# A graph and mixture layer on one Trainium2 core: the linear attention placed in the second graph convolution, with the zero fill in smaller pieces

## The chip, the cores and the metric

The kernel runs on one core of a Trainium2 chip. Times are microseconds of device time of that core, each the median of several runs. Engines are TensorE (PE, with its weight loads as PEld), VectorE (DVE), ScalarE (ACT), GpSimd (POOL) and SyncE (SP), which issues most of the DMAs. Each engine works through its own instructions in order and waits on semaphores; that order is written out by hand in this kernel.

## The reference, cut to what matters

```python
xn = layernorm(x)                                   # x: 3125 nodes x 256
# two graph convolutions over 50,000 edges and self loops
h   = relu(conv(xn, W1) + b1)                       # 256 -> 128
gnn = conv(h, W2) + b2                              # 128 -> 256
# linear attention, 4 heads of 32, 4 memory keys and values
q, k, v = split(rmsnorm(xn) * g_pre @ w_qkv)
q = softmax(q, over the 32 of a head) * 32 ** -0.5
k = softmax(concat(mem_k, k), over nodes)
ctx = k^T v                                         # 32 x 32 a head
mix = rmsnorm((q ctx) @ w_out + b_out) * g_out
x = x + gnn + mix + xn
x = x + xn2 + experts(xn2)                          # xn2 = layernorm(x); 8 experts, the top 2 of each row
```

conv(h, W) is a sum over the edges of h[src] * norm, then the matrix; norm is the product of the inverse square roots of the two degrees.

## The kernel before, in words

The 3,125 nodes lie as 25 tiles of 125 (SLOTS = 25, PT = 125), in five blocks of five tiles (C = 5, W = 5). The edges are laid out on 1,024 steps of 128 edges, cut into eight chunks of 128 steps (CH = 8). For each chunk the kernel builds a table of edge counts (`counts`, 128 x 128 x 125 in fp16) and multiplies it with the node features; two buffers hold tables, so six of the eight are stored to HBM (`kept`) and loaded back for the second convolution.

Building: VectorE writes a one-hot tile (`hot_unit`, L726) for a unit of 8 steps, TensorE multiplies it (`build`, L1255, two halves of four matmuls a unit), ScalarE casts the result into `counts` (`take_counts`, L1596). There are 16 units in a chunk (UNITS). Summing: `add_sum` (L1339) makes one of 125 matmuls of a chunk, in three groups that lie in PSUM banks of their own; when a group ends, ScalarE copies half (`sums_high`, L1658), VectorE adds the other half (`sums_add`, L895), ScalarE scales to the high fp16 part and VectorE takes the low part (`sums_low`, L901). The first matmul of a group waits until VectorE has added the same group of the chunk before (L1344). `merge` and `new_hs` (L1354, L907) put the chunks of layer 1 together and make the hidden state.

Order in time:

1. Edges and x are loaded; `q_spread` lays the edges out; layer norm; the degrees (`degrees`, L1217).
2. Projections (L1268 to L1279): a slot of TensorE transposes a tile of xn and multiplies it with W1 and w_qkv together (`transposes`, `project`). From tile FIRST = 9 each slot also builds a unit of the first chunk. VectorE writes the hot tiles there (L786) and works off each block in `block_done` (L751): the scaling of h, the query maximum and subtraction, the maximum of the keys over the block, and the maximum of |h|. `q_softmax_end` (L742) ends the query softmax; ScalarE takes its exponentials (L1592).
3. Attention (L804 to L886 on VectorE, L1288 to L1333 on TensorE, L1621 to L1656 on ScalarE): the maximum of the keys over all nodes, brought to one row by a transpose and spread by a matmul with `kmax_mat`; subtraction and exponential of the keys; the scale of h for its two fp16 parts (`make_scales`, `spread_scales`, `hs_high`, `hs_low`); the context as 25 matmuls and one for the memory (L1301, L1303); its turn (L1305) and product with w_out (`wmix`, L1307); the router's transposes (L1319); then seven groups of up to four tiles: transposes of q (`q_transposes`, L1315), a copy by ScalarE (`qT`, L1647), the product with `wmix` (L1332), the bias by VectorE (L881), squares by ScalarE (`squares`, L1641). TensorE starts the loop of layer 1 when all seven are taken (L1368).
4. Layer 1 (L1369 to L1389): seven iterations; iteration k builds chunk k + 1 and sums chunk k, interleaved by a due time (L1375). The sums read `hs2`, and so wait for `hs_low`. Then the last chunk with the merges.
5. Layer 2, chunks 0 to 4 (L1470 to L1472): `second_sums` alone on TensorE. VectorE scales the attention's rows, adds them to `acc` and adds b2 in between (`scale_mix`, `add_mix`, `add_b2`, L765 to L782, called in L1038 to L1044).
6. Layer 2, chunks 5 to 7, with the merges, the router, the scatter of rows to the experts (POOL), then the experts over 32 tiles and the gather.

SP's queue (L494 to L578): the loads; the zero fill of `expert_slots` in nine DMAs (L535), after x is in; then six spills of tables, each when its chunk's casts are done (L540 to L542); the reloads; the experts' weights. POOL waits for the mixed rows, then for the fill (L602, L604), before its first scatter. A cast into a buffer waits for the spill of the chunk two back (L1601).

Of the kernel before, what the change touches and what calls it, by code (L numbers as in the profile page):

```python
# [5 lines left out]
ALU = mybir.AluOpType  # L6
# [44 lines left out]
SKIP = 8191  # L51
assert SKIP >= 2 * NODES
# [51 lines left out]
def gps_layer(nc, x, src, dst, gnn_w1, gnn_b1, gnn_w2, gnn_b2, w_qkv, mem_kv, w_out, b_out, g_out,  # L104
              g_pre, router_w, moe_w1, moe_b1, moe_w2, moe_b2, out):
    ctx = ExitStack()
    with ctx:
# [18 lines left out]
        places = sb("places", [P, STEPS // PAIR, 2, PAIR], BF16)  # L126
        brow, key = places[:, :, 0, :], places[:, :, 1, :]
# [15 lines left out]
        eb1 = sb("eb1", [P, 2 * EXPERTS], F32)  # L143

# [15 lines left out]
        with ExitStack() as st:  # L160
# [27 lines left out]
            bout_all = early("bout_all", [P, DIM], F32)  # L188
# [5 lines left out]
            mem_v = early("mem_v", [P, MEM], F32)  # L194
            mem_k = early("mem_k", [P, MEM], F32)
            memkT = early("memkT", [MEM, P], F32)
            memvT = early("memvT", [MEM, P + 1], F32)
            kmax_of = early("kmax_of", [P, C, HID], F32)
            kmax = early("kmax", [P, HID], F32)
            kmax_col = early("kmax_col", [P, 2], F32)  # L200
            kmax_mat = early("kmax_mat", [P, P], F32)
            qred = early("qred", [P, SLOTS * HEADS], F32)
            ctx_sb = early("ctx_sb", [P, P + 1], F32)
            ctx_m = early("ctx_m", [P, P], F32)
            ctxT = early("ctxT", [P, P], F32)
            wmix = early("wmix", [P, DIM], F32)
            zinv = early("zinv", [P, 1], F32)
            zeros = early("zeros", [P, 136], F32)
            wout = early("wout", [P, DIM], F32)
            qT = early("qT", [P, 2, 4 * PT], F32)  # L210
# [29 lines left out]
        with ExitStack() as st:  # L240
            part2 = sb("part2", [P, 2, CH, W * HID], F16, st)
            post = sb("post", [P, W * HID], F32, st)
            aggT = sb("aggT", [P, W, P], F32, st)
            sum_both = sb("sum_both", [P, 2, 2 * HID], F32, st)
            hs2 = sb("hs2", [P, SLOTS, 2, HID], F16, st)
            hot = sb("hot", [P, 2, UNIT // PAIR, 2, P, PAIR], BF16, st)
# [105 lines left out]
        attention_pe = sem("attention_pe")  # L352
        attention_dve = sem("attention_dve")
# [6 lines left out]
        norm_ok = sem("norm_ok")  # L360
# [111 lines left out]

        x_v = x.rearrange("(c p m) f -> p c (m f)", p=PT, m=W)
# [21 lines left out]
        def _(sp):  # L495
# [15 lines left out]
            for lo, hi in ((0, 112), (112, PT)):  # L511
# [6 lines left out]
                (wout[:, :], w_out),  # L518
# [3 lines left out]
                (bout_all[:, :], b_out.rearrange("(a f) -> a f", a=1).to_broadcast([P, DIM])),  # L522
# [8 lines left out]
            assert len(loads) == 14  # L531
# [3 lines left out]
            for e in range(EXPERTS + 1):  # L535
                size = REGION if e < EXPERTS else SLOT
                run = 136
                sp.dma_start(slots[REGION * e:REGION * e + size, :].rearrange("(p s) f -> p (s f)", p=P).rearrange("p (a b) -> p a b", b=run),
                             zeros[:, 0:run].unsqueeze(1).to_broadcast([P, size * ROW // P // run, run])).then_inc(zeroed, 16)
# [39 lines left out]
        IN_W = 16 * 14  # L579
# [4 lines left out]
        def _(pool):  # L584
# [19 lines left out]
            pool.wait_ge(zeroed, 16 * (EXPERTS + 1))  # L604
# [30 lines left out]
        def _(v):  # L635
# [88 lines left out]
            v.reciprocal(dinv[0:PT, :], small[0:PT, 1, :]).then_inc(dinv_ok, 1)  # L724

# [11 lines left out]
            def q_block(c):  # L737

                sl = slice(W * c, W * c + W)
                return qv[:, sl], qr[:, sl], qr[:, sl].unsqueeze(3).to_broadcast([PT, W, HEADS, HEAD_DIM])  # L740
# [45 lines left out]
            for unit in range(UNITS + 2):  # L786
# [4 lines left out]
                if n == FIRST + 1:  # L791
                    block_done(0)
# [1038 lines left out]
```

## Time and profile before

| | us |
|---|---|
| median of 3 runs | 712.48 (711.29 to 712.53) |
| span of the profiled execution | 707.9 |
| its own time: the span, and what lies around it | 707.9, and about 4.6 by the median |
| busy on TensorE, VectorE, ScalarE, GpSimd | 568.2, 500.1, 357.9, 135.8 |
| DMA moved | 121.16 MB |

Start times in rows are counted from the span's first instruction. A row of the timeline or of the chain begins with start and length. In groups of instructions the busy time is followed by the mean of one in ns, then by the idle time in front of it and what ended it. In windows, each engine's busy time stands with its count, then PEclk, the granted TensorE clock as a share of full speed, the busy share of the DMA engines and GB/s. L12 is line 12 of the kernel before.

### The profile page before, as it was taken

Reading aid. Unit: us, or ns where it says so; the run is one execution under the profiler, and the core shown is the slowest. Engines: PE = TensorE matmul, PEld = TensorE weight load, DVE = VectorE, ACT = ScalarE, POOL = GpSimd, SP = SyncE. Lnnn points to the kernel's source line nnn. Section 1 sums busy time; section 2 is a strip of 40 time slices with the busy share of each in tenths; the row PEclk is TensorE's granted clock in tenths of the full one; section 3 lists DMA queues with packets and bytes.
Section 4 is the critical chain, followed back from the end, with each engine's and each line's share of the span. In section 5 each row is a group of like instructions: output and inputs, shape, how many; then the busy total and the mean of one; then the engine's idle time right before and its main releaser. Section 6 shows DMA issues by size and latency. Waiting matters only on the chain.

```text
span 707.9 us, 13494 instructions
## 1 busy us (share of the span) xinstructions
PE 568.2 (80%) x4972; PEld 502.0 (71%) x4972; DVE 500.1 (71%) x1127; ACT 357.9 (51%) x648; POOL 135.8 (19%) x132
## 2 busy tenths in 40 slices
PE   0979983597999999999999999978667879999500
PEld 0235442477999999997899999967556779999500
DVE  6792988737999999995656654434753898888534
ACT  0024864468777777771211124144426758999300
POOL 2000000000000000000000000237437477666500
PEclk9999997689999999999999999999975999999855
DMA  7999999900423554100047675443453255554098
GB/s 184 245 284 283 283 282 282 321 0 2 200 118 150 233 234 175 60 1 2 1 161 305 260 317 208 171 153 95 135 173 105 76 171 174 159 153 135 15 253 289
DMA packets 80157, 121.16 MB, mean 171 GB/s; under 512 B 8573, under 2 KB 68770, under 8 KB 78429
## 3 DMA queue, kind: packets, MB, share of 16 engines
q1 hardware_dynamic: 70621, 107.03, 49.5%
q0 software_dynamic: 9472, 13.27, 5.8%
q8 instruction: 41, 0.67, 0.4%
q14 instruction: 23, 0.19, 0.1%
HBM read 50.00 MB, written 72.21 MB: 173 GB/s over the span
## 4 chain that ended last, share of the span: by engine, by line
PE 62%; DVE 21%; DMA 6%; ACT 6%; issue 3%; SPq 1%; POOL 0%; ACTq 0%; POOLq 0%; DVEq 0%
PE psB L1349 22%; DVE hot L731 7%; PE psB L1548 6%; PE psC L1570 4%; PE psC L1252 4%; DMA back<-expert_out 3%; PE psC L1349 3%; PE psA L1264 3%; PE psD L1264 3%; DMA acc<-in_x_dram 3%; PE psD L1411 2%; PE psD L1570 2%; PE psA L1531 2%; ACT counts L1603 1%; PE psD L1362 1%
## 5 line engine op out<-in xcount | busy, mean ns | idle before, releaser
L1349 PE MATMUL psB<-hs,counts 125*128 125x256 f16 x1600 | 211.0, 274 | 0.0
L1349 PEld LDWEIGHTS psB<-hs,counts 125*128 125x128 f16 x1600 | 172.6, 140 | 0.9
L731 DVE TENSOR_TENSOR hot<-iota_j,places 128x2048 bf16<-128x2048 bf16 x128 | 154.9, 1223 | 19.2 <-PE psA L1264 11.7
L614 POOL DMA_INDIRECT expert_slots<-rows,place x50 | 66.4, 1327 | 76.7 <-issue 44.0
L603 POOL IOTA row_of<- 128x25 f32 x1 | 0.2, 238 | 418.0 <-DVE acc L781 418.0
L1603 ACT CAST counts<-psA 128x1000 f16<-128x1000 f32 x64 | 63.3, 989 | 15.2 <-PE psA L1264 15.2
L1603 ACT CAST counts<-psD 128x1000 f16<-128x1000 f32 x64 | 63.6, 994 | 12.5 <-PE psD L1264 12.4
L1264 PE MATMUL psA<-hot 128*128 128x125 bf16 x512 | 49.5, 220 | 12.9 <-DVE hot L731 7.1
L1548 PE MATMUL psB<-xT_hi,w_now 128*128 128x256 f32 x256 | 49.9, 297 | 6.0 <-ACT w_now L1789 3.0
L1264 PEld LDWEIGHTS psA<-hot 128*128 128x128 bf16 x512 | 38.1, 98 | 22.8 <-DVE hot L731 12.4
L1349 PE MATMUL psC<-hs,counts 125*128 125x256 f16 x400 | 53.5, 275 | 0.0
L1252 PE MATMUL psC<-wcat,xnT 128*125 128x512 f32 x100 | 51.4, 639 | 1.8 <-ACT xnT L1590 1.8
L1264 PE MATMUL psD<-hot 128*128 128x125 bf16 x512 | 49.8, 221 | 0.9 <-DVE hot L731 0.9
L1663 ACT COPY sum_both<-psB 128x256 f32<-128x256 f32 x32 | 12.0, 374 | 66.9 <-PE psB L1349 66.9
L1264 PEld LDWEIGHTS psD<-hot 128*128 128x128 bf16 x512 | 39.8, 99 | 7.9 <-issue 3.3
L1349 PEld LDWEIGHTS psC<-hs,counts 125*128 125x128 f16 x400 | 44.0, 141 | 0.3
L1548 PEld LDWEIGHTS psB<-xT_hi,w_now 128*128 128x128 f32 x256 | 38.2, 196 | 7.1 <-ACT w_now L1789 3.8
L899 DVE TENSOR_TENSOR sum_both<-psB,sum_both 128x256 f32<-128x256 f32 x32 | 13.5, 421 | 38.9 <-ACT sum_both L1663 38.8
L625 POOL DMA_INDIRECT expert_out<-y_first,to_row x34 | 35.0, 1028 | 23.9 <-DVE y_first L1181 17.2
L1789 ACT CAST w_now<-w_split 128x1024 fp32r x32 | 33.7, 1052 | 2.7 <-issue 1.6
L1665 ACT ACTIVATE part<-sum_both 128x256 f16<-128x256 f32 (+1 forms) x48 | 18.3, 381 | 33.0 <-DVE sum_both L899 33.0
L1167 DVE TENSOR_TENSOR h_lo<-g_sb,h_hi 128x512 fp32r<-128x512 f32 x32 | 22.2, 694 | 17.4 <-ACT h_hi L1802 17.4
(316 smaller groups left out, 1043.8 us busy)
## 6 DMA issues: line engine op xcount, KB each, us to landing
expert_slots<-zeros SPq DMA_DIRECT2D x8, 3536.0 KB, 30.1
kept_counts<-counts SPq DMA_DIRECT2D x6, 4000.0 KB, 12.6
counts<-kept_counts SPq DMA_DIRECT2D x6, 4000.0 KB, 12.6
xs<-expert_slots SPq DMA_DIRECT2D x32, 272.0 KB, 2.9
back<-expert_out SPq DMA_DIRECT2D x5, 1120.0 KB
w_raw<-in_L_ffn_w_dram SPq DMA_DIRECT2D x2, 2048.0 KB, 9.3
acc<-in_x_dram SPq DMA_DIRECT2D x1, 2800.0 KB
out_dram<-acc SPq DMA_DIRECT2D x5, 560.0 KB
```

Of the source, the lines that this page charges most:

```text
L614: pool.indirect_dma_start(slots[:, :], bass.IndirectOffsetOnAxis(place[0:PT, j, n:n + 1], 0), rows[0:PT, c, d, :], None).then_inc(spread[s ...
L625: pool.indirect_dma_start(expert_out[:, :], bass.IndirectOffsetOnAxis(to_row[:, t % Y_BUFS, q:q + 1], 0), y_of(t)[:, q, :], None, bounds_c ...
L731: v.tensor_tensor(hot[:, slot].rearrange("p g w n s -> p (g w) n s"), iota_j[:, :, :].unsqueeze(1).to_broadcast([P, 2 * pairs, P, PAIR]), ...
L1167: v.tensor_tensor(h_lo[:, n % 2], g_sb[:, n % 2], h_hi[:, n % 2].bitcast(F32), ALU.subtract).then_inc(hidden_low_ok, 1)
L1252: m = pe.matmul(psC[0:PT, 512 * (n % 2):512 * (n % 2) + 512], xnT[:, n % 2, k, :], wcat[:, k, :], start=(k == 0), stop=(k == 1))
L1264: m = pe.matmul(ps[:, bank + KEYS * q:bank + KEYS * q + KEYS], hot[:, slot, pair, 0, :, s], hot[:, slot, pair, 1, 0:KEYS, s], start=True, ...
L1349: m = pe.matmul(sum_bank(g, d), counts5[0:PT, buf, a, d, :], hs2[0:PT, a, :, :].rearrange("p q f -> p (q f)"), start=first, stop=last, ski ...
L1548: m = pe.matmul(psB[:, at:at + SLOT], w1_now[:, n % 2, 1 - a, k, P * h:P * h + P], (xT_hi, xT_lo)[b][:, n % 2, k, :], start=(i == 0 and k ...
L1570: m = pe.matmul(o, (h_hi, h_lo)[a][:, t % 2, k, P * q:P * q + P], (w2_hi, w2_lo)[b][:, bass.ds(e, 1), k, :].rearrange("p a f -> p (a f)"), ...
L1603: act.copy(counts[:, k % BUFFERS, UNIT * u:UNIT * u + UNIT, :].rearrange("p (h s) j -> p h (s j)", h=2), (psA, psD)[unit % 2][:, :].rearra ...
L1665: act.activation(sum_part(0, chunk, g), sum_place(nth, g), ACT.Copy, scale=1.0 / P).then_inc(sums_high_ok, 1)
L1789: act.copy(w1_now[:, n % 2], w1_split[:, :, bass.ds(e, 1), :, :].rearrange("p s a k f -> p s (a k) f")).then_inc(w1_now_ok, 1)
```

## The change

The attention leaves the place ahead of layer 1. Query and key work leaves `block_done`; each is done later in larger instructions: queries in two parts of 13 and 12 tiles, the keys' maximum and subtraction in one instruction each. The maximum of the keys stands among the merges of layer 1, the rest in chunks 0 to 3 of layer 2. The scales of layer 1 are made during the first iteration's builds, whose first six halves run without sums. The buffers of the attention lie where others are dead by then: in the place of `places`, of `post` and of `hot`; w_out and b_out are loaded when the last unit is built. The router's transposes stand in `degrees`. The zero fill is cut into 17 pieces of 1,664 rows (the last of 256): eleven ahead of the first spill, one behind each spill.

```diff
+ZERO_RUN = 136
+ZERO_ROWS = REGION // 2
+ZERO_PIECES = [(n, min(ZERO_ROWS, EXPERTS * REGION + SLOT - n)) for n in range(0, EXPERTS * REGION + SLOT, ZERO_ROWS)]
...
+        def mix_bank(pair):
+            return (psA[:, 0:512], psA[:, 512:1024], psD[:, 0:512])[pair % 3]
...
-            for e in range(EXPERTS + 1):
...
+            for piece in range(len(ZERO_PIECES) - SPILLED):
+                clear(piece)
             for k in range(SPILLED):
                 sp.wait_ge(counts_ok, UNITS * (k + 1))
                 sp.dma_start(kept[k], counts[:, k % BUFFERS].rearrange("p s j -> p (s j)")).then_inc(kept_ok[k], 16)
+                clear(len(ZERO_PIECES) - SPILLED + k)
+            sp.wait_ge(built, 2 * UNITS * CH)
+            sp.dma_start(wout[:, :], w_out).then_inc(in_late, 16)
+            sp.dma_start(bout_all[:, :], b_out.rearrange("(a f) -> a f", a=1).to_broadcast([P, DIM])).then_inc(in_late, 16)
```

VectorE, projections, scales and layer 1:

```diff
             def block_done(c):
-                v.wait_ge(projected_qkv_ok, W * c + W)
+                v.wait_ge(projected_h_ok, W * c + W)
                 h = hs[0:PT, W * c:W * c + W, :]
                 v.tensor_tensor(h, h, dinv[...], ALU.mult).then_inc(hs_ok, 1)
-                st.did(v.tensor_reduce(r, q, AX.X, ALU.max))
-                st.wait()
-                v.tensor_tensor(q, q, rb, ALU.subtract).then_inc(q_sub, 1)
-                st.did(v.tensor_reduce(kmax_of[0:PT, c, :], qkv[...], AX.X, ALU.max))
                 v.wait_ge(hs_ok, c + 1)
                 st.did(v.tensor_reduce(hs_max[0:PT, c + 1:c + 2], ..., apply_absolute_value=True))
...
             def make_scales():
...
                 v.nop().then_inc(max_ok, 1)
+                v.wait_ge(built, 2 * (UNITS + 2) - 2)
+                hot_unit(0, UNITS + 2)
                 v.wait_ge(max_in, 1)
...
                 v.nop().then_inc(pow_ok, 1)
+                v.wait_ge(built, 2 * (UNITS + 3) - 2)
+                hot_unit(1, UNITS + 3)
                 v.wait_ge(pow_in, 1)
...
+            def key_top():
+                keys = qkv[0:PT, :, HID:2 * HID]
...
+                v.tensor_reduce(kmax[0:PT, :], keys.rearrange("p n f -> p f n"), AX.X, ALU.max).then_inc(kmax_ok, 1)
+            def key_spread():
+                v.wait_ge(kmax_in, 1)
...
+            def key_start():
+                v.wait_ge(kmax_spread, 1)
+                v.tensor_tensor(keys, keys, psC[0:PT, 640:640 + HID].unsqueeze(1).to_broadcast([PT, SLOTS, HID]), ALU.subtract).then_inc(k_sub, 1)
...
             new_hs(0)
             new_hs(1)
+            key_top()
             sums_add(CH - 1, 0)
...
             for n in range(2):
                 hs_low(1, BLOCK_ORDER[n], C + n)
+            key_spread()
             new_hs(4)
```

VectorE, layer 2:

```diff
-            for i in range(C):
-                sums_done(i, 0)
-                scale_mix(i)
-                sums_done(i, 1)
-                add_mix(i)
-                sums_done(i, 2)
-                add_b2(i)
+            query_start(0)
+            key_start()
+            query_start(1)
+            query_end(0)
+            query_end(1)
+            for g in range(SG):
+                sums_done(0, g)
+            context_heads()
+            start_acc(0)
+            context_take()
+            start_acc(1)
+            wmix_take()
+            start_acc(2)
+            sums_done(1, 0)
+            start_acc(3)
+            sums_done(1, 1)
+            start_acc(4)
+            sums_done(1, 2)
+            take_mix(0)
+            take_mix(1)
+            add_mix(0)
+            sums_done(2, 0)
+            take_mix(2)
+            add_mix(1)
+            take_mix(3)
+            add_mix(2)
+            sums_done(2, 1)
+            take_mix(4)
+            add_mix(3)
+            sums_done(2, 2)
+            take_mix(5)
+            add_mix(4)
+            take_mix(6)
+            add_mix(5)
+            sums_done(3, 0)
+            add_mix(6)
...
```

`start_acc` scales a block's five tiles of `acc` and adds b2, `take_mix` adds the bias to a group, two tiles an instruction, and `add_mix` finishes the norm of a group, scales its tiles and adds them to `acc`.

TensorE:

```diff
-            pe.wait_ge(attended_ok, len(TILE_GROUPS))
+            FIRST_ALONE = 6
             for k in range(CH - 1):
-                pe.wait_ge(counts_ok, UNITS * (k + 1))
                 due = 0
                 for j in range(2 * UNITS):
                     g = 2 * UNITS * (k + 1) + j
+                    if k == 0 and j == 4:
+                        spread_scales()
                     build(g, j, j // 2 % 2, (psA, psD)[j // 2 % 2])
-                    while 2 * UNITS * due < (len(SUM_LIST) - 6) * (j + 1):
+                    alone = FIRST_ALONE if k == 0 else 0
+                    if j == alone:
+                        pe.wait_ge(counts_ok, UNITS * (k + 1))
+                    while (2 * UNITS - alone) * due < (len(SUM_LIST) - 6) * (j + 1 - alone):
...
+            key_tops()
             merge(4)
+            key_top_spread()
...
-            for i in range(C):
-                second_sums(i, 0, 5 * Q)
+            second_sums(0, 0, 5 * Q)
+            context()
+            second_sums(1, 0, Q)
+            context_turn()
+            second_sums(1, Q, 2 * Q)
+            mix_weights()
+            second_sums(1, 2 * Q, 4 * Q)
+            q_transposes(0)
+            second_sums(1, 4 * Q, 5 * Q)
+            for s in range(5):
+                q_transposes(s + 1)
+                attend(s)
+                second_sums(2, s * Q, s * Q + Q)
+            q_transposes(6)
+            attend(5)
+            second_sums(3, 0, Q)
+            attend(6)
+            second_sums(3, Q, 5 * Q)
+            second_sums(4, 0, 5 * Q)
             second_sums(5, 0, Q)
```

ScalarE:

```diff
+            act.preload_act_table(ACT.Exp)
+            q_exponential(0)
+            k_exponential()
+            q_exponential(1)
+            act.preload_act_table(ACT.Sqrt)
+            for g in range(SG):
+                second_high(0, g)
+            second_high(1, 0)
+            second_high(1, 1)
+            q_copy(0)
+            second_high(1, 2)
+            q_copy(1)
+            squares(0)
+            q_copy(2)
+            squares(1)
+            second_high(2, 0)
...
```

## Rows read from the trace of the kernel before

**Rows 1.** The chain that ended last, by engine, as shares of the span.

```profile
PE 62%; DVE 21%; DMA 6%; ACT 6%; issue 3%; SPq 1%; POOL 0%; ACTq 0%; POOLq 0%; DVEq 0%
```

**Rows 2.** Windows of the stage ahead of layer 1.

```profile
112.00:121.00 9.00, 0.00 (x0) 0.00 (x0) 8.86 (x11) 2.42 (x4) 0.00 (x0) 0.62 1.16 281
121.00:131.00 10.00, 2.44 (x9) 1.47 (x9) 6.87 (x24) 3.93 (x6) 0.00 (x0) 0.50 1.20 323
```

**Rows 3.** Timeline: first and last step of the attention's relay.

```profile
120.06 1.23 DVE L804 TENSOR_REDUCE kmax<-kmax_of 125x128 f32<-125x640 f32 x1
...
165.45 0.99 ACT L1603 CAST counts<-psA 128x1000 f16<-128x1000 f32 x1
```

**Rows 4.** Window of chunks 1 to 4 of layer 2.

```profile
364.00:418.50 54.50, 54.50 (x502) 54.50 (x501) 36.20 (x95) 8.88 (x26) 0.00 (x0) 1.00 0.75 302
```

**Rows 5.** Timeline of TensorE, projections: builds of four slots.

```profile
72.49 0.63 PE L1264 MATMUL psA<-hot 128*128 128x125 bf16 x8
...
74.90 0.63 PE L1264 MATMUL psD<-hot 128*128 128x125 bf16 x8
...
92.28 0.64 PE L1264 MATMUL psA<-hot 128*128 128x125 bf16 x8 [2.76 <-DVE hot L731]
...
111.21 0.63 PE L1264 MATMUL psD<-hot 128*128 128x125 bf16 x8
```

**Rows 6.** Timeline of TensorE, attention: context, transposes, products of one group.

```profile
130.92 7.59 PE L1301 MATMUL psB<-qkv 125*128 125x129 f32 x50
...
150.72 0.59 PE L1315 MATMUL psD<-ident,qkv 125*128 125x125 f32 x4
...
151.15 1.89 PE L1332 MATMUL psC<-wmix,qT 128*125 128x256 f32 x8
```

**Rows 7.** Groups of instructions by line, all of the span.

```profile
L731 DVE TENSOR_TENSOR hot<-iota_j,places 128x2048 bf16<-128x2048 bf16 x128 | 154.9, 1223 | 19.2 <-PE psA L1264 11.7 <-PE psD L1264 3.5
...
L768 DVE SCALAR_TENSOR_TENSOR qkv<-qkv,mnorm,gout_all 125x256 f32<-125x256 f32 x25 | 10.3, 479 | 0.0
...
L899 DVE TENSOR_TENSOR sum_both<-psB,sum_both 128x256 f32<-128x256 f32 x32 | 13.5, 421 | 38.9 <-ACT sum_both L1663 38.8
...
L760 DVE TENSOR_REDUCE kmax_of<-qkv 125x128 f32<-125x640 f32 x5 | 6.3, 1263 | 0.0
...
L757 DVE TENSOR_REDUCE qred<-qkv 125x20 f32<-125x640 f32 x5 | 4.1, 814 | 0.0
...
L849 DVE TENSOR_TENSOR qkv<-qkv,psA 125x640 f32<-125x640 f32 x5 | 3.7, 817 | 1.1 <-PE psA L1295 1.1
...
L1594 ACT ACTIVATE qkv<-qkv 125x640 f32<-125x640 f32 x5 | 3.7, 746 | 4.5 <-DVE qkv L759 4.5
...
L881 DVE TENSOR_TENSOR qkv<-psB,bout_all 125x1024 f32<-125x1024 f32 x3 | 3.7, 1224 | 2.5 <-PE psB L1332 2.5
```

**Rows 8.** Timeline: the scales and the parts of h.

```profile
128.39 0.12 DVE L815 TENSOR_REDUCE hs_max<-hs_max 125x1 f32<-125x5 f32 x1
...
131.54 3.71 ACT L1630 ACTIVATE hs<-hs,scale  x5 [2.93 <-DVEq L836]
...
133.25 4.06 DVE L841 SCALAR_TENSOR_TENSOR hs<-hs,scale  x5
```

**Rows 9.** Timeline of TensorE: start of iteration 1, and of the first merge.

```profile
186.40 0.41 PE L1264 MATMUL psA<-hot 128*128 128x125 bf16 x4 [0.65 <-DVE hot L731]
...
321.07 2.95 PE L1362 MATMUL psD<-part,sel 128*125 128x512 f16 x20 [0.65 <-ACT counts L1603]
```

**Rows 10.** Window of 25 sums in chunk 6 of layer 2, L1349 alone.

```profile
490.40:494.50 4.10, 4.05 (x25) 3.19 (x23) 0.69 0.26 71
```

**Rows 11.** Timeline of SP's queue: the zero fill.

```profile
23.73 103.83 SPq L538 DMA_DIRECT2D expert_slots<-zeros  x9
```

**Rows 12.** DMA issues: a spill, KB each, median us to landing.

```profile
kept_counts<-counts SPq DMA_DIRECT2D x6, 4000.0 KB, 12.6
```

**Rows 13.** Timeline of TensorE: start of chunk 0 of layer 2.

```profile
350.13 2.35 PE L1349 MATMUL psB<-hs,counts 125*128 125x256 f16 x20
```

More of the change, by code:

```diff
@@ L578, in _ @@
             sp.wait_ge(stored, 32 * C)
-        IN_W = 16 * 14
+        IN_W = 16 * 12
         IN_EDGES = 16 * 10
@@ new lines, in take_mix @@
+            def take_mix(g):
+                n0, tiles = TILE_GROUPS[g]
+                for t in range(0, tiles, 2):
+                    pair, width = (n0 + t) // 2, min(2, tiles - t)
+                    v.wait_ge(attended, pair + 1)
+                    v.tensor_tensor(mix[0:PT, n0 + t:n0 + t + width, :], mix_bank(pair)[0:PT, 0:DIM * width].rearrange("p (t f) -> p t f", f=DIM),
+                                    bout_all[0:PT, :].unsqueeze(1).to_broadcast([PT, width, DIM]), ALU.add).then_inc(attended_ok, 1)
@@ L768, in scale_mix, with add_mix @@
+            def add_mix(g):
+                n0, tiles = TILE_GROUPS[g]
+                now = slice(n0, n0 + tiles)
+                v.wait_ge(attended_norm_ok, g + 1)
+                st.did(v.tensor_scalar(small[0:PT, 3, now], small[0:PT, 3, now], 1e-12, 1.0 / DIM ** 0.5, ALU.max, ALU.mult))
+                st.wait()
+                st.did(v.reciprocal(mnorm[0:PT, now], small[0:PT, 3, now]))
+                st.wait()
+                for n in range(n0, n0 + tiles):
                     v.scalar_tensor_tensor(mix[0:PT, n, :], mix[0:PT, n, :], mnorm[0:PT, n:n + 1], gout_all[0:PT, :], ALU.mult, ALU.mult).then_inc(mix_scaled, 1)
-            def add_mix(c):
-                for n in range(W * c, W * c + W):
+                for n in range(n0, n0 + tiles):
@@ new lines, in key_top_spread, with context @@
+            def key_top_spread():
+                pe.wait_ge(kmax_mat_ok, 1)
+                pe.matmul(psC[:, 640:640 + P], kmax_mat[:], ident[:, :], start=True, stop=True).then_inc(kmax_spread, 1)
+            def context():
+                pe.wait_ge(merge_used, C)
+                pe.wait_ge(mem_ok, 3)
+                pe.wait_ge(k_exp, 1)
+                for n in range(SLOTS):
+                    pe.matmul(psA[:, 0:P + 1], qkv[0:PT, n, HID:2 * HID], qkv[0:PT, n, 2 * HID:3 * HID + 1], start=(n == 0), stop=False)
+                pe.wait_ge(mem_exp, 1)
+                pe.matmul(psA[:, 0:P + 1], memkT[:], memvT[:], start=False, stop=True).then_inc(context_in, 1)
@@ L1643, in _, with hs_high, q_copy @@
-            for g, (n0, tiles) in enumerate(TILE_GROUPS):
+            def hs_high(layer, c):
+                now = slice(W * c, W * c + W)
+                act.activation(hs2[0:PT, now, 0, :], hs[0:PT, now, :], ACT.Copy,
+                               scale=scale[0:PT, 0, layer:layer + 1]).then_inc(hs_high_ok, 1)
+            take_counts(UNITS)
+            take_counts(UNITS + 1)
+            act.wait_ge(scale_ok, 1)
+            for c in range(C):
+                hs_high(0, c)
+            def q_copy(g):
+                tiles = TILE_GROUPS[g][1]
@@ L1656, in _, with squares @@
-            act.preload_act_table(ACT.Copy)
+                    act.wait_ge(attended, (TILE_GROUPS[g - 1][0] + 1) // 2)
+                act.copy(qT[:, g % 2, 0:PT * tiles], (psC, psD)[g % 2][:, 512:512 + PT * tiles]).then_inc(q_transposed_ok, 1)
+            def squares(g):
+                n0, tiles = TILE_GROUPS[g]
+                for n in range(n0, n0 + tiles):
+                    act.wait_ge(attended_ok, n // 2 + 1)
+                    sa.did(act.activation(square[0:PT, n - n0, :], mix[0:PT, n, :], ACT.Square, accum_out=small[0:PT, 2, n:n + 1]))
+                sa.wait()
+                act.activation(small[0:PT, 3, n0:n0 + tiles], small[0:PT, 2, n0:n0 + tiles], ACT.Sqrt).then_inc(attended_norm_ok, 1)
```

351 lines of the change are left out of this document (172 added, 179 removed).

## The prediction, made before the changed kernel was run

> **What bounds the kernel now.** I began with the chain of waits by engine: TensorE carries 62% of what ends last and VectorE 21% [rows 1], so a change pays where TensorE waits, and costs where TensorE is full. Then I cut the span into stages. Ahead of layer 1 TensorE does 0.00 us of work in the 9 us from 112 on and 2.44 in the 10 us after, and the granted clock falls to 0.62 and 0.50, the lower of its two levels (1.2 of 2.4 GHz) [rows 2]. That is the attention, a relay of short steps between three engines, from the maximum over the keys at 120.06 to the first cast of the layer-1 loop at 165.45, some 45 us [rows 3]. In chunks 1 to 4 of layer 2 it is the other way round: TensorE 54.50 of 54.50 us, VectorE 36.20, ScalarE 8.88 [rows 4]. The change takes work from a place where TensorE waits to one where TensorE is the bound but the others have room. So the sum has a large gain, a certain cost (TensorE's own share of the moved work) and an open one (the waits that the relay makes in its new place).
>
> **Projections.** Two builds of neighbouring slots start 2.41 us apart (72.49, 74.90); from 72.49 to 111.21 there are 13 slots, so 31.3 us would do, and 38.7 went by. The 7.4 us between are VectorE's query and key work delaying the hot tiles, as in the 2.76 us ahead of 92.28 [rows 5]. All of that work leaves. Against it stand three router transposes in the degree step: four transposes took 0.59 us [rows 6], small matmuls at half clock somewhat more each; I take 0.8. The last build ends 6.6 us earlier, at 105.2.
>
> **Scales.** Then VectorE has one hot tile (1.22 us) and two passes over the last block (0.8 each, as the query maximum L757, of the same 640 elements) [rows 7] to 108.0. From the maximum to the first scaled copy it took 131.54 - 128.39 = 3.15 us, and the low parts take 4.06 us from their first [rows 8]. Two hot tiles now stand inside this chain; partly they fill its waits, so I add 1.35: scales at 112.5, first copy 0.8 us later, low parts done at 117.4, the hot tile of unit 20 at 118.6. TensorE has built units 16 to 19 and added ten sums by then; the loop runs freely from here.
>
> **First loop.** The six later iterations take (321.07 - 186.40) / 6 = 22.4 us each [rows 9]. A sum costs 54.50 / 502 = 0.109 us [rows 4], so 125 sums are 13.6 us, and a build is 8.8 / 128 = 0.069 us with its waits. The 96 builds and 115 sums left are 6.6 + 12.5 = 19.1 us, to 137.7. TensorE idles before it, so I charge one spell of half clock: 25 sums took 4.05 us at a clock of 0.69 [rows 10], 2.7 at full, 1.3 us more. The loop ends at 139.0 instead of 186.4: **47.4 us earlier**. Bounds: 44 (two more spells and a late hot tile) and 49.5 (no spell, builds without waits). The iterations after it are untouched.
>
> **Queues.** SP loses two front loads and issues 17 zero pieces instead of nine. The fill is 26,880 rows of 1,088 B, 29.2 MB, and held SP for 103.83 us [rows 11], 0.28 MB per us. Eleven pieces, 19.9 MB, hold it to about 95, before the first spill is due (106). Each spill lands in 12.6 us [rows 12] and its piece adds 1.81 / 0.28 = 6.4: 19.0 in an iteration of 22.4. Cost 0, covered by these 3.4 us; without them the casts of the chunk two further on would wait, and TensorE behind them; bounds 0 and +5. The late loads of w_out and b_out have the rest of layer 1. POOL waits for the fill and for the mixed rows, both done before its first scatter is due: 0, and as much at worst as a late piece.
>
> **Turnaround.** The key maximum is now one reduction of 3,200 elements. No row shows it. A maximum of 640 elements read across the tiles (L760) takes 1.263 us, one read along the row (L757) 0.814 [rows 7]. Five of the first are 6.3, of the second 4.1, or 5.7 and 3.5 if a fixed 0.15 is paid once. I take 5.7: L760 reads the same tile in the same order. The Trainium skill, page "SBUF — State Buffer", section "Door 1: The DMA port swizzle (why `[64,N]` ≈ `[32,N]`)", states that each access that crosses to a new line of SBUF pays a penalty; the two rows agree with it. Without the penalty the start of layer 2 would be some 0.4 us earlier. The reduction stands in front of the last chunk's sums on VectorE; the queue has caught up by its third group, where TensorE waited anyway, so merge(4) slips by 0.45. The five small steps of key_spread (1.35) and the matmul that spreads the maximum (0.6) stand before second_sums(0): it starts 1.8 us later than the 350.13 of [rows 13], shifted.
>
> **Chunks 0 to 3 of layer 2**, in the clock of before (47.4 to be taken off). Chunk 0 runs from 351.9 to 365.6. VectorE is free at 357.6 and has the queries (maximum, subtraction, sum, product, each 4.1 in five pieces, less in two) and the key subtraction (3.7) [rows 7] ahead of chunk 0's sums: some 20 us, to 377.4. ScalarE's exponentials (0.746 for 640) [rows 7] lie under that; the keys are ready at 368. TensorE does the context inside the wait (7.59 us for 50 passes [rows 6], begun at the clock of 0.50 that [rows 2] end with; I take 5, and the wait covers 7.6 as well), and chunk 1 starts when VectorE has added chunk 0's first group, at 377.8: a loss of 12.2 us, 5 of it useful. VectorE's context steps let the turn go at 382.9 (2 us of wait), the weights at 386, chunk 1 ends at 395.8. Then each group costs TensorE 0.59 (transposes) + 1.89 (attention) [rows 6] + 2.73 (25 sums) = 5.2. VectorE has 1.3 for taking it (1.22 for 1,024 elements), 8 x 0.41 for scaling and adding (10.3 / 25) and 0.5 of small steps, 5.1 [rows 7], and 1.35 more for each of four groups of sums (an addition of 0.42 [rows 7], a scaling on ScalarE and a subtraction like it, handed on). The two are all but equal, so TensorE waits only about 0.5, and VectorE ends its last mix at 439, chunk 3 ends at 438.6, chunk 4 at 452.4. Before it was 350.13 + 5 x 13.65 = 418.4. With 0.5 for a spell of half clock that VectorE does not cover: **34.5 us later**. TensorE's share of this is 22 (context 5, turn and weights 1, transposes 25 x 0.148 = 3.7, attention 25 x 0.47 = 11.8, the rest key steps); 12.5 are waits. So the lower bound is 22; the upper is the first rival.
>
> **The sum.** -47.4 + 34.5 = -12.9. Behind chunk 4 the queues are as before. The profiled execution spans 707.9 and the runs' median is 712.48, so some 4.6 lie around it: the span comes to 695.0, the time to **699.6 us**.
>
> **Rivals.**
> *The relay stays a relay (slower).* If each link of the attention waits behind in-order work on VectorE, TensorE stands still for the whole 45 us [rows 3] and the 20 us of query and key work: -47.4 + 65 = +18, 730. It decides at VectorE's queue between the query work and take_mix: whether TensorE has sums to run while a link is under way. Against it: 25 or 50 sums, 2.7 to 5.5 us, are laid between the links. Chance 0.08.
> *Half clock in layer 2.* The clock fell to 0.62 and 0.50 where TensorE had nothing or little to do [rows 2], and the waits at the context leave about 10 us nearly empty. If it stays low through chunk 1's sums and their like, 125 sums cost 0.053 more each (4.05 against 2.73 for 25 [rows 10]): +6.6, 706. Against it: in that stretch TensorE waits for VectorE anyway, which covers part. Chance 0.13. The Trainium skill, page "TensorE: Matmul & The Clock Gate", section "HAM oscillation — how this bites in real kernels", has gaps between bursts of matmuls put the clock back; [rows 2] agree, and by that rule this rival is what happens.
> *VectorE keeps ahead.* Shorter instructions in one piece and the 5.7 nearer 3.5 take 7 of the 12.5 us of waits away: 692.5. Chance 0.09.
> *The gain is eaten up.* If spills and pieces do not fit an iteration, 3 us of slip in each of four or five iterations bring the casts to a halt, +13: no change, 712.5. Against it: 19.0 of 22.4. Chance 0.04.
>
> **How the numbers follow.** The forecast has 0.66, with a range of its own of 695 to 704 (front 44 to 49.5, layer 2 some 3 us either way). Faster by over 0.2% (1.4 us, about what can be told from no change) takes it, the half clock and the quick VectorE: 0.88. Same 0.04, slower 0.08. The range for 8 in 10 reaches to the second and third rival: 691 to 707.
>
> **What would show it.** Right: the loop's first full iteration ends near 139, with later ones still 22.4; builds in the projections 2.41 apart throughout; no TensorE wait ended by a spill or a reload; chunk 0 of layer 2 followed by a gap of some 12 us with the context in it, ended by the addition of its first sums; the key maximum near 5.7; chunks 2 and 3 with groups 5.2 apart. Wrong: a layer 2 in which chunks 0 to 4 take over 110 us, or a front that gives less than 44.

## The result, and the profile after

The changed kernel takes 688.1 us (median of 4 runs, 687.69 to 688.73); the kernel before, run beside it, 711.88 (4 runs, 710.77 to 712.53). The ratio is 0.9666 with a 95% interval of 0.9645 to 0.9687: about 24 us faster. The prediction had 699.6 and a range of 691 to 707. So the direction was right, the gain was nearly twice what the sum gave (23.8 against 12.9 us), and the time lies below the range.

| mark, us from the start of the span | before | after | difference |
|---|---|---|---|
| first build of iteration 1 of the layer-1 loop | 186.40 | 138.98 | -47.4 |
| first merge | 321.07 | 272.88 | -48.2 |
| first sum of layer 2 | 350.13 | 302.65 | -47.5 |
| first sum of chunk 5 of layer 2 | 418.4 | 398.3 | -20.1 |
| end of the span | 707.9 | 686.9 | -21.0 |

The table says where to look. The front gives 47.4 us back, layer 2 takes 27.4 of them, and the rest hardly moves. First the chain that ended last, which answers to [rows 1], by engine:

```profile
PE 58%; DVE 21%; ACT 7%; DMA 6%; issue 4%; SPq 1%; POOL 0%; ACTq 0%; POOLq 0%; DVEq 0%
```

VectorE's share stays at 21%, although 45 us of relay left the front: at the start of layer 2 the chain now runs through VectorE alone, from 301.98 to 327.65 us. The two windows of [rows 2], in the profile after (columns: window and its length, busy time of PE, PEld, DVE, ACT, POOL with instructions, granted clock as a share, DMA share, GB/s):

```profile
112.00:121.00 9.00, 6.16 (x40) 4.68 (x39) 7.21 (x10) 5.83 (x8) 0.00 (x0) 0.50 0.98 347
121.00:131.00 10.00, 10.00 (x107) 9.35 (x105) 7.53 (x8) 6.46 (x9) 0.00 (x0) 0.91 0.33 76
```

TensorE is at work in both now, at the lower of its two levels (1.2 of 2.4 GHz) in the first and nearly all of the second at the upper. The timeline has the steps of the front that the prediction put numbers on (last build of the slots, scales, parts of h, hot tile of unit 20, iteration 1), which answer to [rows 5, 8, 9]:

```profile
104.85 0.61 PE L1351 MATMUL psD<-hot 128*128 128x125 bf16 x8
...
112.36 0.15 DVE L872 COPY scale<-psC 128x4 f32<-128x4 f32 x1
...
112.60 3.71 ACT L1756 ACTIVATE hs<-hs,scale 125x640 f16<-125x640 f32 x5 [4.13 <-DVEq L874]
113.47 4.07 DVE L880 SCALAR_TENSOR_TENSOR hs<-hs,scale 125x640 f16<-125x640 f32 x5 [0.95 <-ACT hs L1756]
...
117.45 2.35 DVE L763 TENSOR_TENSOR hot<-iota_j,places 128x2048 bf16<-128x2048 bf16 x2
...
138.98 0.39 PE L1351 MATMUL psA<-hot 128*128 128x125 bf16 x4
```

Then the turn from layer 1 to layer 2 and the query work, in VectorE's timeline:

```profile
282.94 5.88 DVE L890 TENSOR_REDUCE kmax<-qkv 125x128 f32<-125x3200 f32 x1
...
308.14 1.88 DVE L780 TENSOR_REDUCE qred<-qkv 125x52 f32<-125x1664 f32 x1
310.05 1.89 DVE L782 TENSOR_TENSOR qkv<-qkv,qred 125x1664 f32<-125x1664 f32 x1
311.87 3.48 DVE L907 TENSOR_TENSOR qkv<-qkv,psC 125x3200 f32<-125x3200 f32 x1
...
325.50 1.76 DVE L792 TENSOR_TENSOR qkv<-qkv,qred 125x1536 f32<-125x1536 f32 x1
327.18 0.42 DVE L945 TENSOR_TENSOR sum_both<-psB,sum_both 128x256 f32<-128x256 f32 x1
```

and TensorE's beside it (the last brackets hold the idle time before a step and what ended it):

```profile
299.21 2.92 PE L1464 MATMUL psD<-part,sel 128*125 128x512 f16 x20 [1.19 <-DVE part L950]
302.32 0.49 PE L1387 MATMUL psC<-ident,kmax_mat 128*128 128x128 f32 x2 [0.19 <-DVE kmax_mat L901]
302.65 2.35 PE L1451 MATMUL psB<-hs,counts 125*128 125x256 f16 x20
...
318.42 5.82 PE L1395 MATMUL psA<-qkv 125*128 125x129 f32 x50 [1.96 <-ACT qkv L1726]
...
327.65 4.50 PE L1451 MATMUL psB<-hs,counts 125*128 125x256 f16 x25 [2.99 <-DVE sum_both L945]
332.14 0.33 PE L1402 MATMUL psA<-ident,ctx_m 128*128 128x128 f32 x1
```

Chunk 0's sums end at 316.4. Chunk 1's cannot start before VectorE has added the first group of them at 327.18, behind all of the query work: a gap of 11.25 us with the context in it. The stages of layer 2 as windows, the second line being that gap, the third the 25 sums behind it, the fourth chunks 2 and 3 with the mixing:

```profile
302.65:398.30 95.65, 90.69 (x758) 87.19 (x757) 75.94 (x159) 34.36 (x99) 0.24 (x1) 0.98 0.43 172
...
316.40:327.65 11.25, 6.29 (x53) 5.96 (x53) 11.02 (x9) 5.26 (x6) 0.00 (x0) 0.99 0.91 363
327.65:332.10 4.45, 4.45 (x25) 3.53 (x25) 2.98 (x11) 1.54 (x5) 0.00 (x0) 0.63 0.02 7
344.10:384.80 40.70, 40.70 (x325) 38.77 (x324) 34.31 (x91) 18.30 (x74) 0.00 (x0) 1.00 0.50 202
```

In all of chunks 0 to 4 TensorE waits 4.96 us, all of it in the gap. Chunks 2 and 3 are full from end to end, at the upper level of the clock.

### The profile page after: what moved, and what is told of

It is laid out like the page before. It is cut to its first block, busy times and chain, and to the rows that moved or that the text cites. A ratio compares the mean times of both kernels' runs of the same rounds, so it can differ in the third digit from the quotient of the medians.

```text
span 686.9 us, 13452 instructions
## 1 busy us (share of the span) xinstructions
PE 565.1 (82%) x4972; PEld 499.9 (73%) x4972; DVE 498.7 (73%) x1121; ACT 355.4 (52%) x646; POOL 138.1 (20%) x132
## 4 chain that ended last, share of the span: by engine, by line
PE 58%; DVE 21%; ACT 7%; DMA 6%; issue 4%; SPq 1%; POOL 0%; ACTq 0%; POOLq 0%; DVEq 0%
PE psB L1451 20%; PE psC L1339 7%; PE psB L1673 5%; DVE hot L763 4%; DMA back<-expert_out 4%; PE psA L1351 3%; PE psC L1695 3%; PE psC L1451 3%; PE psD L1351 3%; DMA acc<-in_x_dram 3%; ACT counts L1737 2%; PE psD L1519 2%; PE psD L1695 2%; PE psA L1656 2%; DVE stats L697 1%
## 5 line engine op out<-in xcount | busy, mean ns | idle before, releaser
L1451 PE MATMUL psB<-hs,counts 125*128 125x256 f16 x1600 | 214.2, 276 | 6.4 <-DVE sum_both L945 3.0
L654 POOL DMA_INDIRECT expert_out<-y_second,to_row x30 | 31.1, 1038 | 15.3 <-DVE y_second L1265 7.0
## 6 DMA issues: line engine op xcount, KB each, us to landing
kept_counts<-counts SPq DMA_DIRECT2D x6, 4000.0 KB, 12.9
```

Of the source, the lines that this page charges most:

```text
L654: pool.indirect_dma_start(expert_out[:, :], bass.IndirectOffsetOnAxis(to_row[:, t % Y_BUFS, q:q + 1], 0), y_of(t)[:, q, :], None, bounds_c ...
L1451: m = pe.matmul(sum_bank(g, d), counts5[0:PT, buf, a, d, :], hs2[0:PT, a, :, :].rearrange("p q f -> p (q f)"), start=first, stop=last, ski ...
```

## The experiments

All start from the changed kernel but the first.

**What lies around the span.** The kernel before, unchanged.

> The kernel before, unchanged, for its span and its own time run by run. By the spans the change gains 707.9 - 686.9 = 21.0 us, by the medians 711.88 - 688.1 = 23.8. Theory: some 3 us of the gain lie outside the spans, so every run of this kernel is 4 to 5 us longer than its span, where the four runs of the changed kernel are 1.8 to 1.9 longer. Rival: the profiled execution was a short one among its like; then the spans of these runs lie near 709.5 to 710 and the time around them is 1.8 to 1.9 here too.

Measured: 710.58 us (10 runs, 708.96 to 717.51), spans 707.1 to 715.6, and every run 1.9 us longer than its span. Over the 68 runs of this and the other kernels below the difference lies between 1.82 and 1.97. The theory fell and the rival holds, though the median of these spans, 708.65, lies under its 709.5 to 710: nothing of the gain lies outside the spans. The profiled execution of before was a short one (707.9, so about 709.8 as a time, where the runs beside it took 710.77 to 712.53), and the "4.6 around it" of the prediction was 1.9 around it and some 2.7 of scatter.

**The changed kernel again**, as the scale for the runs on its chip.

> The changed kernel, unchanged, beside the kernel before on the chip that the other runs of this call share. It gives the scale for them: ratio to before 0.967 within 0.002, its own time 2 us longer than its span. Theory (what differs between chips and runs is in the stages behind chunk 4): the first loop ends at 139 within 1 us and chunk 5 of layer 2 starts at 398.3 within 1 us here too. Rival (the stages ahead differ as well): these two marks lie over 2 us from there.

Measured: ratio 0.9671 (0.964 to 0.9703), 688.89 us. Iteration 1 starts at 137.75, chunk 5 at 397.0: 1.2 and 1.3 us earlier than in the first profile, just outside the theory's 1, short of the rival's 2. From the first sum of layer 2 to chunk 5 it is 95.6 us in both (397.0 - 301.4; 398.3 - 302.65). Stages are compared by their own length below.

**The wait at chunk 1: order or amount?** VectorE's, ScalarE's and TensorE's lists are put in another order; no instruction is added.

```diff
  VectorE
             query_start(0)
             key_start()
+            sums_done(0, 0)
             query_start(1)
+            sums_done(0, 1)
+            sums_done(0, 2)
             query_end(0)
+            sums_done(1, 0)
             query_end(1)
...
  TensorE
             second_sums(0, 0, 5 * Q)
+            second_sums(1, 0, 2 * Q)
             context()
-            second_sums(1, 0, Q)
+            second_sums(1, 2 * Q, 4 * Q)
             context_turn()
...
                 q_transposes(s + 1)
-                attend(s)
                 second_sums(2, s * Q, s * Q + Q)
+                attend(s)
...
```

> The taking up of chunk 0's sums goes ahead of most of the query work on VectorE and ScalarE, 50 sums of chunk 1 go ahead of the context, the two context steps and the mixing one quarter chunk later. Theory (the wait at chunk 1 is VectorE's order, not its amount of work): TensorE starts chunk 1 at 317 instead of 327.65, has the context inside chunk 1 without idling, its 25 sums behind the context take 2.7 and not 4.5; chunk 4 ends some 6.8 us earlier (4.96 of wait and 1.8 of slow sums), at 391.6, time 681.3 (680 to 683.5). Rival (VectorE is short of time for all of chunks 1 to 3, so the wait only moves behind the context or to the mixing): chunk 4 ends within 2 us of 398.4, time 686 to 689.

Measured: 685.68 us, ratio 0.9643 (0.9608 to 0.9677). Chunk 1 starts at 316.93, without a wait, the context lies inside it, and the 50 sums behind it take 5.67, not 4.50 for 25. But chunk 5 starts at 394.6, not 391.6. TensorE's timeline shows where the rest went:

```profile
316.93 5.62 PE L1452 MATMUL psB<-hs,counts 125*128 125x256 f16 x50
322.39 5.75 PE L1396 MATMUL psA<-qkv 125*128 125x129 f32 x50
...
335.91 0.33 PE L1403 MATMUL psA<-ident,ctx_m 128*128 128x128 f32 x1 [1.76 <-DVE ctx_m L920]
...
363.82 1.13 PE L1434 MATMUL psA<-wmix,qT 128*125 128x256 f32 x4 [0.41 <-DVE qkv L814]
```

The theory holds for the first wait, the rival for a third of the gain: 2.17 us come back at the next two places where TensorE needs VectorE. The time lies outside the ranges of both, 0.3 us under the rival's.

**The same again at those two places.** The context steps of VectorE ahead of `query_end(1)`, the adding of the mixes one group later, the first transposes behind chunk 1's last sums.

```diff
             sums_done(1, 0)
+            context_heads()
             query_end(1)
+            context_take()
             v.wait_ge(acc_scale_ok, 2)
-            context_heads()
-            context_take()
...
-            add_mix(0)
             take_mix(2)
-            add_mix(1)
+            add_mix(0)
             sums_done(2, 1)
             take_mix(3)
-            add_mix(2)
+            add_mix(1)
...
  TensorE
-            q_transposes(0)
             second_sums(1, 4 * Q, 5 * Q)
+            q_transposes(0)
             mix_weights()
```

> On top of the order with the sums first: VectorE's context steps go ahead of the second half of the query ends, the mixes are added one group later, the first query transposes stand behind the last sums of chunk 1. Theory (what that order gave back is once more VectorE's order: 1.76 us at the turn of the context and 0.41 at a bank of mixed tiles): both waits go, chunk 2 starts near 338.4 instead of 340.1, chunk 5 near 392.5 instead of 394.6 and 398.3; some 6 us under the changed kernel by medians (5 to 7). Rival (VectorE has no time left): the 1.8 us come back as a wait at the first mixing or at the sums of chunk 3, and chunk 5 starts within 0.7 of 394.6.

Measured: **681.16 us** (6 runs, 680.01 to 682.58), ratio 0.9574 (0.9545 to 0.9603), against the 688.89 of the changed kernel on the same chip: 7.7 us less, where 5 to 7 were expected. Chunk 2's sums start at 337.51, chunk 5 at 391.1. Chunks 0 to 4 of layer 2 as one window, in the kernel before and in this one:

```profile
350.13:418.40 68.27, 68.27 (x629) 68.27 (x628) 42.62 (x104) 10.73 (x29) 0.00 (x0) 1.00 0.60 241
```

```profile
302.70:391.10 88.40, 88.40 (x758) 86.29 (x756) 75.67 (x159) 33.77 (x99) 0.24 (x1) 1.00 0.46 187
```

TensorE waits nowhere in it, at full clock throughout: the theory holds. So 88.40 - 68.27 = 20.1 us is the bare price of the moved work on TensorE, and the changed kernel's 95.65 holds 7.25 us more: 4.96 of waits, and 2.29 of the same 758 instructions taking longer (90.69 against 88.40), of which the 25 sums behind the gap are 1.77 (4.50 against 2.73). This version beats both kernels.

**Is VectorE as near the bound in chunks 2 and 3 as the prediction had it?** Every pair of mixed tiles is taken twice.

```diff
             def take_mix(g):
...
                     v.wait_ge(attended, pair + 1)
+                    st.did(v.tensor_tensor(mix[0:PT, n0 + t:n0 + t + width, :],
+                                           mix_bank(pair)[0:PT, 0:DIM * width].rearrange("p (t f) -> p t f", f=DIM),
+                                           bout_all[0:PT, :].unsqueeze(1).to_broadcast([PT, width, DIM]), ALU.add))
+                    st.wait()
```

> VectorE takes every pair of mixed tiles twice, 13 instructions of 0.68 us more in chunks 2 and 3, 8.9 us with nothing else changed. Theory (TensorE alone sets the pace of chunks 2 and 3; VectorE is busy 34.3 of 40.7 us there and 3 of 13.6 in chunk 4): groups stay 4.9 us apart within 0.3, chunk 4 ends 0 to 2.5 later, time 688 to 690.6. Rival (the two are all but equal, as the prediction had it): each group grows by its 1.3, +7 to +9, time 695 to 697.

Measured: 696.09 us (4 runs), ratio 0.9786 (0.9749 to 0.9822). The time lies in the rival's range, but only 5.8 of the 9.7 us between the two spans come ahead of chunk 5. The groups of chunk 2 follow each other at 346.46, 351.35, 356.24, 361.12: 4.89 us, as before. Then it breaks:

```profile
365.94 1.13 PE L1436 MATMUL psA<-wmix,qT 128*125 128x256 f32 x4 [0.63 <-DVE qkv L817]
...
372.09 1.96 PE L1436 MATMUL psA<-wmix,qT 128*125 128x256 f32 x4 [2.18 <-ACT qT L1774]
373.84 1.91 PE L1436 MATMUL psD<-wmix,qT 128*125 128x256 f32 x4
...
379.01 0.70 PE L1436 MATMUL psA<-wmix,qT 128*125 128x256 f32 x2 [0.52 <-ACT qT L1774]
```

Chunk 5 starts 5.8 us later (404.1 against 398.3), of which 0.2 lies ahead of chunk 2: more than the theory's 2.5, less than the rival's 7. For four groups TensorE sets the pace, but that does not mean that VectorE has room. Already in the changed kernel, from the second group on, it works almost without a pause:

```profile
350.54 0.69 DVE L814 TENSOR_TENSOR qkv<-psD,bout_all 125x512 f32<-125x512 f32 x1 [3.35 <-PE psD L1433]
...
384.36 0.48 DVE L830 SCALAR_TENSOR_TENSOR acc<-acc,acc_scale,qkv 125x256 f32<-125x256 f32 x1
```

```profile
350.54:376.00 25.46, 25.46 (x197) 23.96 (x196) 23.66 (x61) 13.11 (x55) 0.00 (x0) 1.00 0.45 179
```

There VectorE begins to take the groups at 350.54, 356.76, 361.54, 367.57 and 373.22, 5.67 us apart on average where TensorE's are 4.89 apart. So it falls behind, and TensorE does not see it, since three banks (`mix_bank`) lie between the two and chunk 3 ends with sums alone. VectorE ends its last mix at 384.84, chunk 3 ends at 384.63. The average that the theory went by, 34.3 of 40.7 us busy, hides this: 3.35 of the 6.4 us of idle time lie ahead of the second group.

With the double taking the lag grows faster, and from the fifth group on TensorE meets it, at a bank and through ScalarE: the copy of the queries waits behind the high parts of the sums, which wait for VectorE. Waits are 3.3 us (0.63 + 2.18 + 0.52), and the two pairs of products after the longest one run at 1.96 and 1.91 instead of 1.03, 1.8 us more. Of the 8.9 us added, 5.6 reach TensorE in chunks 2 and 3, 1.45 go into VectorE's idle time ahead of the second group (3.35 us, here 1.90), and VectorE ends its last mix 1.9 us further behind chunk 3. The theory is wrong on the room, the rival on what follows for the first groups.

**Was there room for the key maximum?** It is taken twice.

```diff
+                st.did(v.tensor_reduce(kmax[0:PT, :], keys.rearrange("p n f -> p f n"), AX.X, ALU.max))
+                st.wait()
                 v.tensor_reduce(kmax[0:PT, :], keys.rearrange("p n f -> p f n"), AX.X, ALU.max).then_inc(kmax_ok, 1)
```

> The maximum over the keys is taken twice, 5.9 us more on VectorE ahead of the last chunk's sums. Theory (the one maximum costs nothing because it fills VectorE's room there, and no room is left: VectorE idles 0.43 us between 282.8 and 301): the last merge and the first sums of layer 2 start 5 to 6 us later (near 308.2 instead of 302.65) and chunk 5 as much (403.5 to 404.5). Rival (there is room left, as the prediction had the queue caught up by the third group of sums): 0 to 2 us later.

Measured (one run): the last merge waits 7.19 us instead of 1.19, all of the second maximum. The first sum of layer 2 comes at 310.2, where this run's first merge (272.32 against 272.88) would put 302.1: 8.1 us later, more than the 5.99 that the instruction takes. The rest is in the last merge's duration:

```profile
297.40:304.60 7.20, 0.06 (x1) 0.00 (x0) 6.07 (x10) 1.30 (x4) 0.00 (x0) 0.65 0.00 1
304.60:310.20 5.60, 5.55 (x23) 3.57 (x24) 2.72 (x8) 2.45 (x4) 0.00 (x0) 0.54 0.00 0
```

After 7.2 us without work TensorE runs the merge at a granted clock of 0.54, nearly all of it at the lower level: its 20 products take 5.43 us where they took 2.92. The theory holds, above its numbers (chunk 5 starts at 406.2, expected by 404.5): the first maximum fills VectorE's room, and a second one costs more than itself. (What the first leaves VectorE, from 282.8 to the start of layer 2, is four short waits for ScalarE, 1.8 us in all; the expectation counted the last of them, 0.43.)

**What is the split of the zero fill worth?** All 17 pieces ahead of the spills.

```diff
-            for piece in range(len(ZERO_PIECES) - SPILLED):
+            for piece in range(len(ZERO_PIECES)):
                 clear(piece)
             for k in range(SPILLED):
...
-                clear(len(ZERO_PIECES) - SPILLED + k)
```

> All 17 pieces of the zero fill go ahead of the spills again. Theory (the queues had room either way, so the split earns nothing): the first spill is issued near 127 instead of 106.7 and lands near 140, 20 us ahead of the first cast of chunk 2; iterations stay at 22.3, time 688.1 within 1. Rival (the split is what lets the first loop start 47 us earlier): the casts of chunk 2 or 3 wait for spills that are late, 3 to 13 us, time 691 to 701.

Measured: 694.81 us (6 runs), ratio 0.9764 (0.9732 to 0.9796). The first spill is issued at 127.89 instead of 106.71. ScalarE's first cast of chunk 2, and TensorE's first build behind it, show what that does:

```profile
143.32 0.99 ACT L1736 CAST counts<-psA 128x1000 f16<-128x1000 f32 x1 [2.67 <-DMA kept_counts<-counts]
```

```profile
144.45 0.39 PE L1350 MATMUL psA<-hot 128*128 128x125 bf16 x4 [2.11 <-ACT counts L1736]
```

Iteration 1 of the loop takes 24.5 us (sums from 139.8 to 164.3), the later ones 22.3: TensorE waits 2.1 for this cast. The rival holds, at less than its price (2.7 us for the cast, 3 to 13 expected), and once. Here chunk 5 starts 2.7 us later than in the first profile; the remaining 3.6 of the spans' difference (693.2 against 686.9) lies behind chunk 5, where the same instructions take 288.6 us in the changed kernel's first profile, 290.9 in its second, and 292.2 here (288.2 to 292.5 over all runs). So 2.1 us are shown; whether a place for the fill also weighs on the last stages stays open.

**Why are the later iterations shorter?** One line of TensorE's goes back, for iterations 1 to 6.

```diff
+                    if k and j == 0:
+                        pe.wait_ge(counts_ok, UNITS * (k + 1))
                     build(g, j, j // 2 % 2, (psA, psD)[j // 2 % 2])
-                    if j == alone:
+                    if k == 0 and j == alone:
                         pe.wait_ge(counts_ok, UNITS * (k + 1))
```

> Of the changed kernel one line goes back: in iterations 1 to 6 of the layer-1 loop TensorE waits for the counts ahead of the first build, not behind it. Theory (this line makes the iterations shorter, 22.32 against 22.45, since one build then lies under the wait): the iterations grow by 0.13 each, and from the end of the first loop to the first merge it is 0.8 longer (133.9 becomes 134.7). Rival (the iterations are shorter for another reason, such as what the queues carry): 133.9 within 0.2.

Measured (one run): from the first build of iteration 1 (139.59) to the first merge (274.26) it is 134.67 us, against 133.90 in the changed kernel (133.88 in its second profile) and 134.67 in the kernel before [rows 9]. In the waits of TensorE over these iterations (total us, times, longest), the kernel before, then the changed one, then this run from behind its first wait on:

```profile
PE psA L1264 <- DVE hot L731: 3.9, 6, 0.6
```

```profile
PE psB L1451 <- ACT counts L1737: 2.1, 5, 0.4
```

```profile
PE psA L1351 <- DVE hot L763: 3.2, 5, 0.6
```

In the changed kernel the wait for a hot tile at the head of every iteration is gone, a shorter one for the counts has come; with the line put back the wait for the hot tile is back. The theory holds: 0.8 us are this line.

## Why the prediction was right and wrong

**The step that failed** is the sum's term for layer 2, "34.5 us later": 28.1 were measured. The mechanism was as forecast, TensorE's share of the moved work and waits beside it, but both parts were priced too high: 22 on TensorE where 20.1 came, and 12.5 of waits where 8.0 came. The second miss is the base, 4.6 us around the span where there are 1.9. Neither takes the time out of the range by itself (699.6 - 6.4 = 693.2), both together do (689.8).

**Right: the front.** The projections ran through (last build of slot 24 ended at 105.46; forecast 105.2), scales at 112.36 (112.5), low parts done at 117.5 (117.4), the hot tile of unit 20 near 118.6 (118.6), first loop ended at 139.0 (139.0). The 47.4 us are measured as forecast. That it fits to the tenth is partly luck: the spell of half clock cost 1.8 us (13 sums and 12 builds took from 118.72 to 122.72 at a granted clock of 0.50, 4.0 us where they were priced at 2.2), not 1.3, and the rest of the loop ran 0.6 faster than priced. No run undoes a part of the front by itself, except the order of the fill; that the gain is the relay's absence is read from the timeline.

**Right: the queues**, for the right reason. The eleven pieces held SP until 87.9, the first spill went out at 106.71, landings took 12.9 [rows 12], and no cast waited. The run with the fill in front shows that this cover was needed: TensorE waited 2.1 us without it.

**Missed: the iterations**, -0.8. The prediction called them untouched; the diff moves the wait for the counts behind the first build of each, and that had been read over.

**Turnaround: the size right, the slip not.** The maximum took 5.88 (5.7 taken). But the last merge did not slip at all (299.21 - 272.88 = 26.33 us behind the first, before 347.38 - 321.07 = 26.31), and layer 2 started 0.7 late, not 1.8: "the five small steps of key_spread" were added as if they stood alone, while four of them end under the merge and only the last and its matmul stand ahead of the sums. (The working's own terms, 0.45, 1.35 and 0.6, add up to 2.4; the 1.8 leaves the matmul out.) The sentence "the queue has caught up by its third group" was wrong as well, without a price: VectorE has no room left there, as the doubled maximum shows.

**The gap at chunk 1: right**, 11.3 us for 12.2, ended by the addition of chunk 0's sums as forecast. The context in it took 5.82, not 5.

**Wrong: the sizes in layer 2.** By stages, in us:

| stage of layer 2 | forecast | measured |
|---|---|---|
| start, later than the first merge's shift | 1.8 | 0.7 |
| chunk 0 | 13.7 | 13.75 |
| gap | 12.2 | 11.25 |
| chunk 1 | 18.0 | 16.45 |
| chunks 2 and 3 | 42.8 | 40.55 |
| chunk 4, and a spell of half clock | 14.3 | 13.65 |
| all of it, less 68.3 for chunks 0 to 4 before | 34.5 | 28.1 |

The largest miss is the group of chunks 2 and 3, put at "0.59 (transposes) + 1.89 (attention) [rows 6] + 2.73 (25 sums) = 5.2". The first two are durations of listed stretches that overlap what follows. Starts of successive steps are 0.43, 1.73 and 2.73 apart, 4.89 a group. In chunk 1 the 2 us of wait at the context's turn did not come, as TensorE was late itself: the 25 sums before it were slow, 1.8 us that had been put at 0.5 elsewhere. The other half of the sentence, that VectorE and TensorE "are all but equal" in the groups, holds: VectorE's last mix was forecast 0.4 us behind the end of chunk 3 and came 0.2 behind it.

**The split of those 34.5**: 22 on TensorE and 12.5 of waits was forecast. The version without waits shows 20.1: by starts, 6.1 for the context (5 forecast), 0.5 for turn and weights (1), 13.5 for transposes and products (15.5). In the changed kernel there are 4.96 us of waits, 2.29 of slower instructions and 0.7 of late start beside it, 8.0 in all.

**Wrong: the base.** The prediction set the time around the span to 4.6; it is 1.9. The sum by the spans would have been 695.0 + 1.9 = 696.9. The 11.5 us from 699.6 to 688.1 are thus 6.4 (layer 2: 28.1 is the first merge's shift of 48.2 less chunk 5's of 20.1), 0.8 (iterations), 0.9 (the stages behind chunk 4, 288.6 against 289.5, within what they scatter), and 3.4 of base (4.6 less the 1.2 by which the median exceeds the profiled span).

**Of the rivals** the half clock came in small: 1.8 us of the 6.6 it had, since it lasted 25 sums. "VectorE keeps ahead" (692.5) was the nearest in number, not in cause: the maximum took 5.88 and VectorE did not keep ahead. The relay stayed one in a single place, the gap at chunk 1. The two reorderings show that this was order and not amount, though with little to spare: in chunks 2 and 3 of the second one VectorE is busy for 37.94 of 40.50 us (337.50 to 378.00).

## What to carry to other kernels

When steps are moved under a full engine, price them from the starts of successive instructions, not from their listed durations, and read in-order queues as lists: a 0.4 us addition behind 19 us of other work held TensorE for 5 us and two reorderings without a single instruction less were worth 7 us. Fill a wait with work that is ready: behind three of the waits here the first work ran slow as well. Do not take an average busy share for room: look at how far the engine behind lags from group to group. Take the base of a forecast from the profiled execution's own time, and look at every line that a diff moves in a loop that "stays as it is".

## What the runs showed of the hardware

A wait can cost TensorE more than its length. In the changed kernel, behind 2.99 us of idling, 25 sums took 4.50 us at a granted clock of 0.63 in place of 2.73; with the maximum taken twice, behind 7.19 us, a merge took 5.43 in place of 2.92 at 0.54; with the mixed tiles taken twice, behind 2.18 us, two pairs of products took 1.96 and 1.91 in place of 1.03 at 0.52. The Trainium skill, page "TensorE: Matmul & The Clock Gate", section "HAM oscillation — how this bites in real kernels", has gaps between bursts put the clock back; these three rows agree, the one behind 2.18 us for a gap shorter than the waits of that section's example. That one was not expected: between 346.5 and 369.9 TensorE had idled 0.63 us in all.

Not every wait did this. Behind 1.96 us the context took 5.82, at a granted clock of 1.00, where it took 5.75 without a wait. Behind the 2.11 us of the run with the fill in front, builds and sums ran at 1.00 as well. What decides between these cases no run here isolates.

A maximum of 3,200 elements read across the tiles takes 5.88 us, 1.84 ns an element, where a subtraction over the same 3,200 in the order of the tiles takes 3.48 (L907), 1.09 ns, and a maximum of 1,664 along the row 1.88 (L780), 1.13 ns.
